# Three taps of two chunks moved to TensorE, seven q projections held back, loads of x spread over the steps

### Which function is being tuned?

```python
# layer 0, per image: x is (C=128, H=128, W=128)
e = x + position                                   # two fixed planes, alternating by channel
e = depthwise_conv3x3(e, conv_w) + conv_b          # nine taps per channel
xf = e as (H*W, C)
xf = (xf - mean) * rsqrt(var + 1e-5) * ln_g + ln_b # over channels
q, k, v = split(xf @ qkv_w.T)                      # 8 heads of 16
q, k = relu(q), relu(k)
context = k^T v                                    # per head, over all H*W pixels
out = (q context) / (q . sum of k)                 # needs the finished context
x1 = out @ proj_w.T + proj_b + x
# layer 1: channel attention, a depthwise convolution, a 2-D FFT branch and two gates, on x1
```

### Which lines change?

Taps 0, 1 and 2 of chunks 0 and 1 leave VectorE: TensorE multiplies the rows of x by scaled copies of the centring matrix, which ScalarE prepares, as it does that of the middle tap. TensorE's opening run of matmuls waits for a memset in place of a load, and has 18 matmuls of 128 columns in place of 8 of 256. The q of chunks 25 to 31 is made later: of 25 and 26 in the last steps of the first stage, of 27 to 29 between the small operations that follow the context, and of 30 and 31 beside the first two `read_out` calls. Their normalised chunks are kept in buffers into which x was loaded ahead for the second stage, so these loads wait for the q. From 26 on q alternates between two PSUM banks. Pieces 5 to 15 of x are asked for one by one after q stores and no longer all at the beginning.

```diff
@@ -40,6 +40,8 @@
 DVE_TAPS = ((0, 1, 2, 3, 5, 6, 7), (0, 1, 2, 3, 5, 6, 7))
 ACT_TAPS = ((8,), (8,))
 PE_TAP = 4
+FIRST_DVE_TAPS = (3, 5, 6, 7)
+FIRST_PE_TAPS = (0, 1, 2)
 QUAD = 32
 
 LN_EPS = 1e-5
@@ -268,18 +270,20 @@
             return ring[:, slot, 0:4 * width].rearrange("p (b n) -> p b n", n=width)
 
 
+        held_q, first_pieces = STEPS - 7, 5
+
         def patch(t): return 0 + t % 4
         junk = 5
-        patch_w, center_tap = 6, 7
+        patch_w, center_tap, first_mixes = 6, 7, 31
         spread = mix
         def seeds(n): return (32, 34)[n % 2]
-        def xf(t): return 18 + t % 2
+        def xf(t): return (4, 8, 9, 15, 31)[t - held_q] if held_q <= t < STEPS - 2 else 18 + t % 2
         def k_t(t): return 20 + t % 2
         def part(t): return 22 + t % 4
         def parts(n): return part(2 * n)
 
 
-        def q_out(t): return (16, 17, 30)[t % 3]
+        def q_out(t): return (22, 23, 34, 35)[t - STEPS + 5] if STEPS - 5 <= t < STEPS - 1 else (16, 17, 30)[(t - int(t == STEPS - 1)) % 3]
         def q_in(t): return 26 + t % 4
         def x_in_b(t): return (4, 8, 9, 15)[t % 4]
         def gram_parts(t): return 0 + 2 * (t % 2)
@@ -357,6 +361,10 @@
             return next(t for t in range(STEPS) if late_taps_by(t + 1) > g) - 1
 
         def s_bank(t): return (0, 5, 7)[t % 3]
+
+        def q_bank(t):
+
+            return 7 if t > held_q and (t - held_q) % 2 else 5
 
         def small_out():
 
@@ -487,6 +495,7 @@
         pool_chain = sem("pool_chain")
         patch_chain = sem("patch_chain")
         patch_made = sem("patch_made")
+        mixes_made = sem("mixes_made")
         small_dve = sem("small_dve")
         small_act = sem("small_act")
         small_pe = sem("small_pe")
@@ -588,7 +597,7 @@
             load_piece(2)
             for i, name in enumerate(WEIGHTS):
                 sp.dma_start(nat[:, i, :], w[name]).then_inc(loads, 16)
-            for n in range(3, PAIRS):
+            for n in range(3, first_pieces):
                 load_piece(n)
 
             def load_chunk(t):
@@ -596,6 +605,13 @@
                 done(sp, read_made, t, 4)
                 moved(sp, q_stored, chunk_of(t))
                 sp.dma_start(flat(q_in(t)), q_d[chunk_of(t)]).then_inc(q_loaded[t % 4], 16)
+                if t >= 4:
+                    load_x(t)
+
+            def load_x(t):
+
+                if t < 4:
+                    done(sp, q_made, held_q + t)
                 done(sp, x1_done, t, 4)
                 sp.dma_start(flat(x_in_b(t)), image_rows(x, chunk_of(t))).then_inc(x_reloaded[t % 4], 16)
 
@@ -603,9 +619,13 @@
 
                 done(sp, q_done, t)
                 sp.dma_start(q_d[t], flat(q_out(t))).then_inc(q_stored[t % 4], 16)
-                if t == STEPS - 4:
+                if t % 2 == 0 and first_pieces + t // 2 < PAIRS:
+                    load_piece(first_pieces + t // 2)
+                if t == held_q - 1:
                     for n in range(4):
                         load_chunk(n)
+                if held_q <= t < held_q + 4:
+                    load_x(t - held_q)
 
             def store_x1(t):
 
@@ -651,11 +671,38 @@
                 return mm(out, left[0], right[0], start=False, stop=True)
 
 
-            pe.wait_ge(squares_in, 16)
-            for _ in range(8):
-                mm(bank[:, 2, 0:256], square("center"), squares[:, 0:2, :], start=True, stop=True)
-            pe.wait_ge(patch_chain, 2)
-            mm(bank[:, 7, 384:512], spread[:, :], square("center"), start=True, stop=True).then_inc(patch_made, 1)
+            pe.wait_ge(dve_ready, 1)
+            for _ in range(18):
+                mm(bank[:, 2, 0:128], plane_a[:, 0, 0:128], plane_a[:, H + 1, 0:128], start=True, stop=True)
+
+            def center_rest(t):
+
+                if t == 0:
+                    pe.wait_ge(patch_chain, 2)
+                    mm(bank[:, 7, 384:512], spread[:, :], square("center"), start=True, stop=True).then_inc(patch_made, 1)
+                    pe.wait_ge(conv_first, 1)
+                else:
+                    pe.wait_ge(conv0, 1)
+                pe.wait_ge(patch_chain, 4)
+                moved(pe, patch_in, t)
+
+            def center_first(t):
+
+                if t == 0:
+                    pe.wait_ge(mixes_made, 1)
+                    pe.wait_ge(x_first, 16)
+                else:
+                    pe.wait_ge(x_in[0], 16)
+                for k in range(4):
+                    o = bank[:, t, k * 128:(k + 1) * 128]
+                    for i, j in enumerate((PE_TAP,) + FIRST_PE_TAPS):
+                        m = ring[:, center_tap, 0:128] if j == PE_TAP else ring[:, first_mixes, (i - 1) * 128:i * 128]
+                        mm(o, plane_a[:, t * ROWS + k + j // 3, j % 3:j % 3 + W], m, start=i == 0, stop=False)
+                    if k == 0:
+                        center_rest(t)
+                    mm(o, rounded(patch(t))[:, k * 128:(k + 1) * 128], ring_r[:, patch_w, 0:128], start=False, stop=False)
+                    last = mm(o, flat(part(t))[:, k * 128:(k + 1) * 128], square("center"), start=False, stop=True)
+                last.then_inc(centered, 1)
 
             def turn_weights(t):
 
@@ -681,12 +728,11 @@
 
             def center(t):
 
-                if t:
-                    pair_done(pe, conv0, t)
-                else:
-                    pe.wait_ge(conv_first, 1)
+                if t < 2:
+                    center_first(t)
+                    return
+                pair_done(pe, conv0, t)
                 done(pe, normed_t, t, 2)
-                pe.wait_ge(patch_chain, 4)
                 moved(pe, patch_in, t)
                 for k in range(4):
                     o = bank[:, t % 2, k * 128:(k + 1) * 128]
@@ -719,8 +765,8 @@
 
             def make_q(t):
 
-                done(pe, q_done, t, 1)
-                mm(bank[:, 5, :], weight("q0"), flat(xf(t)), start=True, stop=True).then_inc(q_made, 1)
+                done(pe, q_done, t, 2 if t > held_q else 1)
+                mm(bank[:, q_bank(t), :], weight("q0"), flat(xf(t)), start=True, stop=True).then_inc(q_made, 1)
 
             def add_context(t):
 
@@ -730,19 +776,32 @@
                               start=t == 0 and k == 0, stop=t == STEPS - 1 and k == 3)
                 last.then_inc(ctx_added, 1)
 
+            def first_held_q(t):
+
+                if t == STEPS - 3:
+                    make_q(held_q)
+
+            def second_held_q(t):
+
+                if t == STEPS - 2:
+                    make_q(held_q + 1)
+
             skewed([(2, last_two_at_once(turn_normed)), (0, center), (0, turn_weights), (0, prepare), (3, add_context), (2, last_two_at_once(make_k)),
-                    (2, before(STEPS - 2, make_q))])
-            make_q(STEPS - 2)
-            make_q(STEPS - 1)
-
+                    (2, before(held_q, make_q)), (2, first_held_q), (2, second_held_q)])
+
+            make_q(held_q + 2)
             pe.wait_ge(small_dve, 1)
             nc.tensor.transpose(bank[:, 6, 0:128], ctx_x[:, :], square("ident")).then_inc(small_pe, 1)
+            make_q(held_q + 3)
             pe.wait_ge(small_dve, 2)
             mm(bank[:, 6, 0:128], ctx_t[:, :], weight("v0"), start=True, stop=True).then_inc(small_pe, 1)
-
-
-            all_done(pe, q_done)
+            make_q(held_q + 4)
             pe.wait_ge(small_dve, 3)
+
+            def last_q(t):
+
+                if t < 2:
+                    make_q(held_q + 5 + t)
 
             def read_out(t):
 
@@ -784,6 +843,8 @@
 
                 x1_low_made(pe, t)
                 done(pe, gelu_done, t, 1)
+                if t == 0:
+                    all_done(pe, q_done)
                 mm_split(bank[:, 5, :], (high("ff1"), low("ff1")), (rounded(x1_high(t)), rounded(x1_low(t)))
                          ).then_inc(ff1_made, 1)
 
@@ -816,7 +877,7 @@
                 if t >= STEPS - 2:
                     add_gram(t)
 
-            skewed([(0, read_out), (1, turn_out), (2, project), (3, turn_x1), (4, make_ff1), (5, add_gram_early), (5, make_s),
+            skewed([(0, read_out), (0, last_q), (1, turn_out), (2, project), (3, turn_x1), (4, make_ff1), (5, add_gram_early), (5, make_s),
                     (5, add_gram_late)])
 
             def columns(t):
@@ -997,6 +1058,11 @@
                 if n == 0:
                     act.wait_ge(x_first, 16)
                     op(four(flat(seeds(0))), tap_half(0, j), ACT.Copy, scale=taps0[:, j:j + 1]).then_inc(first_seeded, 1)
+                    act.wait_ge(squares_in, 16)
+                    op(ring[:, center_tap, 0:128], square("center"), ACT.Copy, scale=taps0[:, PE_TAP:PE_TAP + 1])
+                    for i, k in enumerate(FIRST_PE_TAPS):
+                        last = op(ring[:, first_mixes, i * 128:(i + 1) * 128], square("center"), ACT.Copy, scale=taps0[:, k:k + 1])
+                    last.then_inc(mixes_made, 1)
                     act.wait_ge(x_in[0], 16)
```

(35 more changed lines are left out.)

### Where does the old version spend its time?

One profiled execution on the slowest core, in us unless ns is written; L12 is line 12 of the kernel. 1 busy time (PEld: TensorE's weight loads), 2 busy tenths in 40 slices (PEclk: granted clock), 3 DMA queues, 4 the chain that ended last, 5 costly groups with the idle time before them and its releaser, 6 DMA issues.

```text
span 727.3 us, 15461 instructions; the slowest of 8 cores (722.1 to 727.3 us)
## 1 busy us (share of the span) xinstructions
PE 683.8 (94%) x4149; PEld 542.3 (75%) x4149; DVE 577.6 (79%) x963; ACT 459.9 (63%) x1101; POOL 249.0 (34%) x324
## 2 busy tenths in 40 slices
PE   4599999999978999999979999999998999999996
PEld 3588888888856889989867888888875555555553
DVE  5989999999226777777744589989985899999974
ACT  2467667666615666666656877878775656565653
POOL 4010010010002545555523366766750233323232
PEclk9899999999968999999999999999999999999999
DMA  7994233332424555555313233232420578787887
GB/s 191 230 253 150 88 104 102 91 101 87 131 74 131 175 174 163 175 173 162 114 43 119 88 99 107 89 112 92 115 62 1 73 90 113 91 114 93 111 129 118
DMA packets 60722, 85.89 MB, mean 118 GB/s; under 512 B 5592, under 2 KB 24032, under 8 KB 60640
## 3 DMA queue, kind: packets, MB, share of 16 engines
q1 hardware_dynamic: 46896, 60.25, 27.4%
q0 software_dynamic: 13744, 24.67, 22.0%
HBM read 51.86 MB, written 40.89 MB: 128 GB/s over the span
## 4 chain that ended last, share of the span: by engine, by line
PE 85%; DVE 5%; issue 3%; DMA 3%; ACT 2%; DVEq 0%; SPq 0%; POOL 0%; ACTq 0%; POOLq 0%
PE bank L853 8%; PE bank L694 5%; PE bank L729 4%; PE bank L696 4%; PE bank L716 4%; PE bank L940 4%; PE bank L864 4%; PE bank L723 4%; PE bank L913 4%; PE bank L914 4%; PE bank L830 4%; PE bank L752 4%; PE bank L922 4%; PE bank L840 4%; PE bank L889 3%; PE bank L956 3%
## 5 line engine op out<-in xcount | busy, mean ns | idle before, releaser
L1558 DVE SCALAR_TENSOR_TENSOR ring<-plane_a,taps,ring 128x1024 f32<-128x1024 f32 x112 | 151.4, 1356 | 4.5
L1324 DVE SCALAR_TENSOR_TENSOR ring<-plane_a,taps,ring 128x1024 f32<-128x1024 f32 x105 | 132.8, 1277 | 6.6 <-PE bank L696 4.3
L1715 POOL TENSOR_TENSOR ring_r<-ring,ring_r 128x512 fp32r<-128x512 f32 x31 | 39.9, 1286 | 118.8 <-ACT ring_r L1065 118.8
L1694 POOL DMA_DIRECT2D ring_r<-in_patches x32 | 16.9, 534 | 148.3 <-PE bank L696 148.3
L1759 POOL DMA_DIRECT2D out<-ring x30 | 25.6, 855 | 117.6 <-DVE ring L1644 96.5
L853 PEld LDWEIGHTS bank<-ring,squares 128*128 128x128 f32 x256 | 48.1, 190 | 19.7 <-issue 14.1
L853 PE MATMUL bank<-ring,squares 128*128 128x260 f32 x256 | 61.4, 383 | 0.8 <-DVE ring L1539 0.8
L1539 DVE TENSOR_TENSOR ring<-ring,bank 128x260 f32<-128x260 f32 x128 | 45.8, 420 | 16.0 <-ACT ring L1145 13.5
L694 PE MATMUL bank<-ring,plane_a 128*128 128x128 f32 x256 | 57.6, 308 | 0.0
L1013 ACT ACTIVATE ring<-bank 128x128 f32<-128x128 f32 x128 | 33.7, 278 | 29.5 <-PE bank L696 29.5
L696 PE MATMUL bank<-squares,ring 128*128 128x128 f32 x256 | 50.9, 281 | 0.0
(11 more groups left out here) (206 smaller groups left out, 1872.8 us busy)
## 6 DMA issues: line engine op xcount, KB each, us to landing
out<-ring POOLq DMA_DIRECT2D x60, 256.0 KB, 5.0
ring<-x_scratch SPq DMA_DIRECT2D x34, 256.0 KB, 2.7
ring_r<-in_patches POOLq DMA_DIRECT2D x32, 256.0 KB, 3.1
q_scratch<-ring SPq DMA_DIRECT2D x32, 256.0 KB, 2.0
ring<-q_scratch SPq DMA_DIRECT2D x32, 256.0 KB, 3.3
ring<-in_x SPq DMA_DIRECT2D x32, 256.0 KB, 3.7
x_scratch<-ring SPq DMA_DIRECT2D x32, 256.0 KB, 2.2
out<-x_scratch SPq DMA_DIRECT2D x30, 256.0 KB, 3.4
```

The costliest lines, as they stand in the source:

```text
L1324: v.scalar_tensor_tensor(out=eight(parts(n)), in0=tap_rows(n, own[m]), scalar=taps0[:, own[m]:own[m] + 1], in1=eight(parts(n) if m else se ...
L1558: v.scalar_tensor_tensor(out=eight(convs_v(n)), in0=tap_rows(edge_pair(n), own[m]), scalar=taps1[:, own[m]:own[m] + 1], in1=eight(convs_v( ...
L1715: g.tensor_tensor(rounded(x1_low(t)), flat(x1_out(t)), rounded(x1_high(t)).bitcast(F32), ALU.subtract).then_inc(x1_low_done, 1)
```

### How long did it take before?

| what | value |
|---|---|
| time, median of 3 runs (range) | 728.11 us (727.35 to 728.52) |
| the profiled execution | 728.86 us, span 727.3 us |
| TensorE busy | 683.8 us, 94% |
| VectorE busy | 577.6 us, 79% |
| ScalarE busy | 459.9 us, 63% |
| TensorE busy, 40 to 60 us / 60 to 100 us / 100 to 150 us | 19.6 / 40.0 / 49.9 us |
| TensorE clock granted, 205 to 210 / 210 to 215 / 215 to 220 us | 0.62 / 0.50 / 0.51 of full |
| TensorE clock granted, 20 to 25 / 30 to 35 us | 0.69 / 0.71 of full |
| `make_q` (line 723), both passes, in the chain of waits | 0.86 us |
| `read_out` (line 752), 8 passes, at 207 us / at 235 us | 2.15 / 1.09 us |

### Did it help?

Change in run time: -1.4%.

The changed kernel takes 717.7 us (717.3 to 717.8), the kernel before 727.9 us in the same comparison: ratio 0.9858, interval 0.9839 to 0.9877, 10.2 us less. In some executions the cores of one die show a lower granted clock and take longer (741.2 us in one of the four here); ranges, ratios, intervals and means over runs leave these out, medians count them. The profiled execution took 717.56 us, its slowest core 716.0 us.

A forecast was written before the change was run, and what follows sets the result against it. VectorE's taps bound up to about 32 us, TensorE to about 200 us, a serial chain at half clock from 202 to 220 us. Terms 2.4 + 1.9 + 1.4 + 1.2 = 6.9 us gave 721.2 us, range 717.5 to 725.5 us.

The forecast's parts named there:

- Beginning: Up to about 32 us: 5 us less VectorE work on two chunks, 2.4 us gained, 2.6 us lost to x's load.
- from there TensorE is never idle for long: First stage from about 32 to about 200 us: TensorE is never idle for long.
- a plain shift: Everything behind the counted places is bound by TensorE and should only shift, with no gain of its own.
- End of the first stage: Before the finished context: 2.6 us less of TensorE, but taps give way by 1.7 us only; 1.9 us counted.
- Context to first `read_out`: Between the stages: q between the small operations cuts 5.0 us to 3.6 us, 1.4 us gained.
- The two q made beside the first `read_out` calls: First `read_out` calls: the two q left fall beside waits for VectorE's division and cost nothing.
- The clock: First `read_out` calls: busier TensorE may keep more clock, 2.15 us would be 1.09 us; 1.2 us estimated.
- The way to a slower kernel: Second stage's first steps: late x and q loads hold `read_out` or x's addition some 9 us, 730 us; slower 0.05.

### Why was the prediction right, and by what it fell short?

Forecast were 721.2 us (717.5 to 725.5) from 728.1 us, faster; measured were 717.7 us, 10.2 us less than before in place of 6.9 us. Direction and order of size were right; the time lies only 0.2 us inside the range. The main cause of the outcome is that a serial part at either end of the first stage became shorter while the same TensorE work was kept. The beginning, up to VectorE's first tap of the first pair of chunks, lost 4.6 us in the mean of the cores; the way from the last chunks through the context to the fourth `read_out` lost 5.6 us (1.6 + 1.9 + 2.1). With the seven q held back and only what belongs to them, the kernel took 724.0 us against 728.0 us. With three taps of two chunks moved to TensorE and the new opening matmuls, and nothing else, it took 726.0 us. Smaller parts are a wait that was dropped (1.3 us in its stretch) and loads of x that no longer stand in front of q stores (2.0 to 2.3 us). Neither had a term in the forecast. Without them the changed kernel would take about 721.3 us, an estimate from these two figures, and that this is so near to the 721.2 us forecast is in part luck: the terms that it did have missed by 0.3 to 0.5 us each, in both directions.

**Beginning: 2.4 us forecast, 2.0 us alone (2.9 us in the mean of whole cores), more together with the spread loads.** The step was that three taps fewer on two chunks free VectorE of 5 us and that the load of x for the first pair takes half of it back. Of the mechanism this holds: after the change VectorE stands idle for 2.19 us on the slowest core, until the seed that waited for x is there. On the eight cores this idle time is 0 to 2.3 us. The size came from a single core. On it the first tap of the pair could move from 20.77 us to 18.35 us. Over the eight cores that tap moved by 4.6 us in the mean, since the seeds before began anywhere from 15.2 to 17.3 us, and the core I read was one of the latest. The earlier start alone gave only 2.0 us of time. Part of the rest went into waits for q buffers: q was ready sooner, all the loads of x were still being issued ahead of the first q store, and ScalarE stood for up to 4.2 us, on the slowest core. What the new opening matmuls of TensorE do alone was not tried.

**The spread loads: no term in the sum, 2.0 to 2.3 us.** The forecast spoke of late loads only as a risk. Alone they brought nothing (728.01 us against 727.88 us). In the changed kernel, with all of x asked for at the beginning, the context was finished 2.5 us later in the mean and the ratio to the kernel before rose from 0.9858 to 0.9889, about 2.3 us; the mean of whole cores rose from 713.5 to 715.5 us. What shows the cause is that there ScalarE stood for 0.8 to 5.0 us for a q buffer on every core and with the loads spread on none, while the sync engine, on the core with the 5.0 us, issued twelve loads of x from 19 to 48 us in front of the first store. The intervals of the two ratios overlap, which leaves the size uncertain, not the wait. The Trainium skill, page "DMA: Bandwidth & Descriptors", section "Issuing engines are not separate DMA queues", says that DMAs started by any engine end on the same 16 DMA engines, and that using more issuing engines saves only the time of the issuing sequencer, usually small beside the DMA itself. Here it was not small: 28.9 us for twelve loads in a row, where one load issued later, behind a store, took 0.44 us. Why the row takes so long is not shown, and no run here tried another issuing engine.

**The middle of the first stage: forecast as a plain shift, measured 1.5 us less.** The step "from there TensorE is never idle for long" hid a loop between two engines, though TensorE was busy for 49.9 of the 50 us from 100 to 150 us: VectorE's next taps wait for `center`, and `center` waits for VectorE's last tap, once for each pair. On this loop lay one wait instruction of TensorE for a condition that had long been true. The change dropped it while moving code, and neither the description of the change nor the prediction noted that line of the diff. With that one line back in the changed kernel, chunk 4 to chunk 28 took 130.95 us for 129.68 us: 1.27 us for 12 pairs, 0.11 us each. The cost lies between the end of VectorE's last tap of a pair and the first matmul of `center`, 0.48 us in the mean with the wait and 0.36 us without. The time was 719.0 us for 717.7 us, a difference that the intervals of the two ratios don't separate, and 0.7 us in the mean of whole cores. The Trainium skill, page "Perfetto Trace Analysis", section "Sequencer-only Instruction (DRAIN, etc)", has every such instruction fetched, decoded and only then looking at its semaphore, with that part missing from the profile. That agrees with a cost that stands on no row of its own and shows only as a longer gap between rows of two engines.

**End of the first stage: 1.9 us forecast, 1.6 us measured.** Three q fewer in front of the finished context are 2.6 us of TensorE, and VectorE's taps limited what of it counts. The forecast read that limit from a slack of 1.7 us between VectorE's last tap and the `center` behind it. The traces agree with such a limit: the slack is 0.4 us after the change, as between every pair in the middle of the stage. So 1.4 us of it could go, not 1.7 us, and the forecast's 1.9 us stands above both without a row for the rest.

**Context to first `read_out`: 1.4 us forecast, 1.9 us measured.** With the q laid between the small operations and on two banks, the chain takes 3.1 us for 5.0 us. The two q made beside the first `read_out` calls cost nothing, as forecast: with them the first three steps take 8.97 us, and with dummy matmuls in their place 8.98 us.

**The clock: 1.2 us forecast, 2.1 us gained and about 1.3 us given back.** Before, the granted clock was 0.62, 0.50 and 0.51 from 205 to 220 us, that is its lower level of 1.2 GHz for most of the time, after gaps of TensorE in the chain of small operations and before the second `read_out` (0.9, 0.5, 1.1 and 1.8 us on the slowest core). The dummy matmuls settle that this is a cost of its own. With none of the change made and 15 useless matmuls added, the kernel before took 725.7 us for 728.0 us, and its first three `read_out` steps 8.98 us for 11.07 us, the changed kernel's 8.97 us. The Trainium skill, page "TensorE: Matmul & The Clock Gate", section "HAM oscillation — how this bites in real kernels", describes short bursts of matmuls that start cold each time after a wait for a DMA; here the waits are for VectorE's small operations, and the rows from 205 to 220 us, at 0.62, 0.50 and 0.51, show the same loss. What the forecast left out is the step behind it. The fifth `read_out` waits for a q that can only be asked for once the first chunk is added up. Its row on the slowest core, before and after:

```profile
225.69 1.20 PE L752 MATMUL bank<-read,ring 128*128 128x136 f32 x8 [3.45 <-DMA ring<-q_scratch]
```

```profile
215.46 2.15 PE L811 MATMUL bank<-read,ring 128*128 128x136 f32 x8 [3.55 <-DMA ring<-q_scratch]
```

It waited 3.45 us before and 3.55 us after, and after the change the clock falls there (0.66 from 215 to 220 us, and 2.15 us for this `read_out`); before, on that core, it falls behind it (0.67 from 225 to 230 us). From the fourth to the seventh `read_out` the profiled cores took 14.4 us in the mean before and 15.4 us after. All kernels together show more than these two profiles. The three whose clock was down in the first three steps took 13.1 to 14.4 us there (13.6 us in the mean), the five whose clock was up 14.1 to 15.4 us (14.9 us). The lowest of the five is the changed kernel with one wait put back, so single profiles scatter by as much as the difference. By the two means about 1.3 us are given back, from one profile of each kernel. In the five the waits for q from the fifth `read_out` to the seventh add up to 2.9 us in place of 2.3 us, and the clock granted between these two is below 0.9 on 28 of 40 cores, where in the three it is on 3 of 24. About 0.5 us of the loss is thus a longer wait; that the later fall of the clock is the rest was not tried.

**The way to a slower kernel** that the forecast named, 730 us by late loads in the second stage, did not come: the wait of the fifth `read_out` for q was about as long as before (3.55 us for 3.45 us on the slowest cores), and `read_out` to the end took 490.6 us for 491.0 us from the seventh on.

**Does it add up?** The three taps moved, alone, gave 2.0 us, the q held back, alone, 4.0 us, the loads spread, alone, 0, and the dropped wait 1.3 us: 7.3 us. The 2.3 us that the spread loads are worth only beside the earlier start bring it to 9.6 us, of 10.2 us measured; 0.6 us stay unassigned, and the uncertainty of each part is of that size or more. In means of whole cores, where one slow core counts for less, the same parts are 2.9 + 4.6 + 0.7 + 2.0 = 10.2 us, of 10.4 us measured.

### What carries over to other kernels?

Where two engines wait for each other once per round, list every instruction between the blocking wait and the first useful operation: one wait for a condition already true cost 0.11 us per round here, on no row of the profile, and in a diff it is one line. Put independent TensorE work (or, if there is none, dummy matmuls) into a serial chain of small operations, and then look where the next wait lets the clock fall, as part of the gain goes there. When a start is brought forward, check what the queue in front of the first store holds, and read such a start on all cores, since the same load let its seed begin anywhere from 15.2 to 17.3 us here.

### What did the runs show that I had not expected?

Fifteen dummy matmuls made a kernel faster by 2.3 us, though TensorE was the busiest engine with 94% of the span. A wait for a condition already true cost 0.11 us each time it stood on the loop. And a change that was worth nothing by itself (728.01 us for 727.88 us) was worth about 2 us once the start was earlier.
